# Re-ordering the first unit, the statistics, the mixture splits and the drain of a fused linear-attention and channel-mix kernel

### What does this kernel compute?

```python
xn = layernorm(x)
# attention without softmax, 16 heads of 16 channels
q, k, v, u = split(xn @ Wqkvu.T + bqkvu, 4)
q, k = lrpe(silu(q)), lrpe(silu(k))            # [t * cos(theta * n), t * sin(theta * n)]
o = einsum('bhmn,bhne->bhme', einsum('bhmd,bhnd->bhmn', q, k), v)
attn = (u * (layernorm(o) * ln_w + ln_b)) @ Wout.T + bout
# channel mix: x_prev is xn shifted by one token
xr = mu_r * xn + (1 - mu_r) * x_prev
xk = mu_k * xn + (1 - mu_k) * x_prev
ffn = sigmoid(xr @ W_r.T) * (relu(xk @ W_k.T) ** 2 @ W_v.T)
out = x + attn + ffn
```

### What does the change do?

No arithmetic is added or taken away but the warming matmuls at the start, which go from nine to eleven, four of them between the two halves' transposes. The first unit's second half is normalised behind the first half's high part. The layer norm's statistics of unit s + 2, instead of s + 1, are taken in turn s, behind the k-v sum; the norm of unit s + 1 comes ahead of the mixture's high part. The split of the mixing weights is cut in three, two of them in turn 1. In the drain, the mixture of the last unit starts in turn 7, and VectorE's and ScalarE's orders are laid anew; TensorE's order in the drain stays.

```diff
             rstd_x(1, 3, slice(0, T))
+            rstd_x(2, 4, slice(0, T))
             for s in range(1, U):
...
                 carry(s)
-                if s + 1 < U:
-                    rstd_x(s + 1, parts(s + 1), slice(0, T))
                 if c is not None:
...
                     rstd_o(c, 1)
+                if s + 2 < U:
+                    rstd_x(s + 2, parts(s + 2), slice(0, T))
             for c in range(TAIL, U):
...
 
-            def split_mix():
+            def split_mix(of, scale):
                 act.wait_ge(mix_loaded, 16)
-                nc.scalar.activation(mix_hi[:, 2], mix_raw[:, 2], ACT.Copy, scale=0.5).then_inc(mix_hi_ready, 1)
-                nc.scalar.activation(mix_hi[:, 0:2], mix_raw[:, 0:2], ACT.Copy).then_inc(mix_hi_ready, 1)
-                nc.scalar.activation(mix_hi[:, 3], mix_raw[:, 3], ACT.Copy).then_inc(mix_hi_ready, 1)
+                nc.scalar.activation(mix_hi[:, of], mix_raw[:, of], ACT.Copy, scale=scale).then_inc(mix_hi_ready, 1)
 
...
             norm_x(0, 1, (0, 1))
-            norm_x(0, 2, (2, 3))
             keep_xn(0, 1, first)
             high_xn(0, 1, first)
+            norm_x(0, 2, (2, 3))
             keep_xn(0, 2, second)
...
             keep_kv(0, 3)
+            keep_q(0, 0)
             norm_x(1, 3, range(T))
-            keep_q(0, 0)
             keep_q(0, 1)
-            keep_xn(1, 3, whole)
             keep_u(0, 0)
             keep_u(0, 1)
+            keep_xn(1, 3, whole)
             high_xn(1, 3, whole)
-            keep_rot(0)
             act.wait_ge(block_step, BLOCK_STEPS)
...
             nc.scalar.activation(turn[:, 0], turn_a[:, 1], ACT.Sin, bias=half_pi[:], scale=-1.0).then_inc(block_ready, 1)
-            split_mix()
-            keep_rot(1)
+            keep_rot(0)
+            split_mix(slice(0, 2), 1.0)
 
...
                 keep_kv(a, 2)
+                if s == 1:
+                    keep_rot(1)
                 scale_xr(g, 0)
...
                 scale_xr(g, 1)
-                high_xk(g)
                 if s + 1 < U:
                     norm_x(s + 1, parts(s + 1), range(T))
+                high_xk(g)
                 keep_q(a, 0)
...
                 keep_q(a, 1)
+                if s == 1:
+                    split_mix(2, 0.5)
+                    split_mix(3, 1.0)
                 high_xr(g)
...
                     high_xn(s + 1, parts(s + 1), whole)
+                else:
+                    scale_xk(F7, 0)
+                    scale_xk(F7, 1)
                 relu_k(g, 0)
...
             C4, C5, C6, C7 = range(TAIL, U)
-            scale_xk(F7, 0)
-            scale_xk(F7, 1)
             tanh_r(F6, TAIL, 0)
+            high_xk(F7)
             tanh_r(F6, TAIL, 1)
-            scale_kv(C5)
-            high_xk(F7)
             scale_xr(F7, 0)
             scale_xr(F7, 1)
+            scale_kv(C5)
             norm_o(C4, 0)
...
             affine(C4, 1)
-            norm_o(C5, 0)
             high_g(C4, U, 0)
             high_g(C4, U, 1)
+            norm_o(C5, 0)
             scale_kv(C6)
-            norm_o(C5, 1)
             relu_k(F7, 0)
             relu_k(F7, 1)
+            norm_o(C5, 1)
             square_k(F7, 0)
...
             aggr_x(0, 2, (2, 3))
-            dve.wait_ge(bk_hi_ready, 1)
-            nc.vector.tensor_tensor(bk_pair[32:64], b_k[32:64], bk_pair[32:64].bitcast(F32), ALU.subtract).then_inc(bk_ready, 1)
             dve.wait_ge(w_loaded[0], 16)
...
                                     ).then_inc(w_lo_ready, 1)
+            dve.wait_ge(bk_hi_ready, 1)
+            nc.vector.tensor_tensor(bk_pair[32:64], b_k[32:64], bk_pair[32:64].bitcast(F32), ALU.subtract).then_inc(bk_ready, 1)
+            low_xn(0, 1, first)
             dve.wait_ge(consts_loaded, 16)
             angle_product()
-            low_xn(0, 1, first)
+            low_xn(0, 2, second)
             angle_turns()
-            low_xn(0, 2, second)
             angle_remainder()
...
             ins.then_inc(mix1_ready, 1)
+            block_angles()
             dve.wait_ge(rot_ready, 2)
...
                 rotate_k(0, t)
-            block_angles()
             low_xn(1, 3, whole)
+            add_kv(0)
+            stats_x(2, range(T))
+            aggr_x(2, 4, range(T))
             dve.wait_ge(block_ready, 1)
             nc.vector.tensor_scalar(turn[:, 2], turn[:, 1], -1.0, None, ALU.mult).then_inc(block_neg, 1)
-            dve.wait_ge(block_ready, 2)
-            dve.wait_ge(block_neg, 1)
-            add_kv(0)
-            dve.wait_ge(mix_hi_ready, 1)
-            nc.vector.scalar_tensor_tensor(mix_lo[:, 2], mix_raw[:, 2], 0.5, mix_hi[:, 2].bitcast(F32),
-                                           ALU.mult, ALU.subtract).then_inc(mix_lo_ready, 1)
-            for i in (0, 1, 3):
-                dve.wait_ge(mix_hi_ready, 2 if i < 2 else 3)
-                nc.vector.tensor_tensor(mix_lo[:, i], mix_raw[:, i], mix_hi[:, i].bitcast(F32), ALU.subtract
-                                        ).then_inc(mix_lo_ready, 1)
-            dve.wait_ge(rot_t_ready, 2)
-            rotate_q(0, 0)
-            rotate_q(0, 1)
 
...
                     finish(c - 1, 1)
-                if s + 1 < U:
-                    stats_x(s + 1, range(T))
-                    aggr_x(s + 1, parts(s + 1), range(T))
+                if s == 1:
+                    dve.wait_ge(mix_hi_ready, 1)
+                    nc.vector.tensor_tensor(mix_lo[:, 0:2], mix_raw[:, 0:2], mix_hi[:, 0:2].bitcast(F32), ALU.subtract
+                                            ).then_inc(mix_lo_ready, 1)
                 rotate_k(a, 0)
...
                     stats_o(c, 0)
+                if s == 1:
+                    dve.wait_ge(rot_t_ready, 2)
+                    rotate_q(0, 0)
+                    rotate_q(0, 1)
                 mix_xr(g)
...
                 rotate_k(a, 3)
+                if s == 1:
+                    dve.wait_ge(mix_hi_ready, 2)
+                    nc.vector.scalar_tensor_tensor(mix_lo[:, 2], mix_raw[:, 2], 0.5, mix_hi[:, 2].bitcast(F32),
+                                                   ALU.mult, ALU.subtract).then_inc(mix_lo_ready, 1)
+                    dve.wait_ge(mix_hi_ready, 3)
+                    nc.vector.tensor_tensor(mix_lo[:, 3], mix_raw[:, 3], mix_hi[:, 3].bitcast(F32), ALU.subtract
+                                            ).then_inc(mix_lo_ready, 1)
                 low_xr(g)
...
                     low_xn(s + 1, parts(s + 1), whole)
+                else:
+                    mix_xk(F7)
                 low_ka(g, 0)
...
                 add_kv(a)
+                if s + 2 < U:
+                    stats_x(s + 2, range(T))
+                    aggr_x(s + 2, parts(s + 2), range(T))
                 if f is not None:
...
             C4, C5, C6, C7 = range(TAIL, U)
-            mix_xk(F7)
+            turn_kv(C5)
+            stats_o(C4, 0)
             finish(C4 - 1, 0)
             finish(C4 - 1, 1)
-            turn_kv(C5)
+            stats_o(C4, 1)
             low_xk(F7)
-            stats_o(C4, 0)
-            stats_o(C4, 1)
             mix_xr(F7)
...
             stats_o(C5, 0)
-            low_xr(F7)
             for j in range(C):
...
             turn_kv(C6)
+            low_xr(F7)
             add_x(F6)
...
             low_ka(F7, 1)
-            stats_o(C6, 0)
             for j in range(C):
                 gate_u(C5, j)
+            stats_o(C6, 0)
             for j in range(C):
...
 
+            def keep_warm(n):
+                for i in range(n):
+                    nc.tensor.matmul(kv_ps[:, i % 4 * P:(i % 4 + 1) * P], ident, ident, start=True, stop=True)
+
             def project_kv(u):
...
                     proj_kv(u, t)
+                    if u == 1 and t == 1:
+                        pe.wait_ge(rot_t_ready, 1)
+                        turn_rot(1)
 
             pe.wait_ge(consts_loaded, 16)
-            for i in range(9):
-                nc.tensor.matmul(kv_ps[:, i % 4 * P:(i % 4 + 1) * P], ident, ident, start=True, stop=True)
+            keep_warm(7)
             turn_xn(0, (0, 1))
+            keep_warm(4)
             turn_xn(0, (2, 3))
...
             proj_qu(q_ps[1], Q0 + P, q_proj)
-            pe.wait_ge(xn_t_ready, 2)
-            turn_xn(1, range(T))
             proj_qu(u_ps[0], U0, u_proj)
...
             proj_qu(u_ps[1], U0 + P, u_proj)
+            pe.wait_ge(xn_t_ready, 2)
+            turn_xn(1, range(T))
+            gather_kv(0)
             pe.wait_ge(xn_t_ready, 3)
             turn_rot(0)
-            gather_kv(0)
-            pe.wait_ge(rot_t_ready, 1)
-            turn_rot(1)
 
...
                 if s == 1:
-                    pe.wait_ge(mix_lo_ready, 4)
+                    pe.wait_ge(mix_lo_ready, 1)
                 g = F6 if s == U - 1 else f
...
                 pe.wait_ge(relu_ready, 2 * f + 2)
+                if s == 1:
+                    pe.wait_ge(mix_lo_ready, 2)
                 mix_v(f, 0)
...
                 if c is not None:
```

(1 more changed line is left out.)

### What does the profiler show before the change?

The page is one execution under the profiler, slowest core; times in us unless marked ns, Lnnn a source line. Parts: engine busy times, 40 slices in busy tenths (PEclk is TensorE's granted clock), DMA queues, the critical chain, the costliest instruction groups (busy, mean ns, idle before and its releaser), DMA issues.

```text
span 284.1 us, 4994 instructions
## 1 busy us (share of the span) xinstructions
PE 258.5 (91%) x1730; PEld 215.0 (76%) x1730; DVE 217.7 (77%) x481; ACT 192.6 (68%) x347; POOL 43.0 (15%) x66
## 2 busy tenths in 40 slices
PE   2699977997999799999999999999999998589975
PEld 2587856886888688988888888888898887378953
DVE  3884797569659779887788799777777899739873
ACT  2677967839936983899198946897359846476560
POOL 2311022003002000420024002400012005303110
PEclk9979997999999999999999999999999999979997
DMA  7603103100400110020032003000120012010211
GB/s 238 269 7 107 44 1 107 43 2 0 148 2 0 74 78 0 2 74 2 0 148 66 13 2 139 10 2 0 74 77 1 2 74 76 0 73 2 76 74 74
DMA packets 4488, 15.50 MB, mean 55 GB/s; under 512 B 496, under 2 KB 624, under 8 KB 4336
## 3 DMA queue, kind: packets, MB, share of 16 engines
q1 hardware_dynamic: 4176, 14.68, 14.2%
q10 hardware_dynamic: 288, 0.50, 0.7%
HBM read 10.99 MB, written 4.19 MB: 53 GB/s over the span
## 4 chain that ended last, share of the span: by engine, by line
PE 70%; DVE 12%; ACT 8%; issue 4%; POOL 3%; DMA 1%; ACTq 0%; DVEq 0%; POOLq 0%
PE ch_ps L927 28%; PE tok_ps L911 12%; PE ch_ps L920 12%; PE tok_ps L974 7%; PE kv_ps L960 4%; ACT x_in L305 3%; PE turn_ps L899 3%; PE turn_ps L985 2%; DVE stats L560 1%; DMA x_in<-x_tm 1%; DVE xn_lo L740 1%; PE tok_ps L914 1%; DVE xk_mix L697 1%; DVE stats L580 1%; DVE q_rot L643 1%
## 5 line engine op out<-in xcount | busy, mean ns | idle before, releaser
L326 ACT ACTIVATE k_sb<-tok_ps 128x256 f32<-128x256 f32 x32 | 12.3, 385 | 36.2 <-PE tok_ps L914 36.1
L268 POOL TENSOR_TENSOR rstd<-ve,neg_half 128x2 f32<-128x2 f32 x16 | 18.3, 1143 | 86.0 <-DVE nmr L588 86.0
L260 POOL TENSOR_TENSOR rstd<-ve,neg_half 128x4 f32<-128x4 f32 (+1 forms) x9 | 11.1, 1236 | 130.5 <-DVE nmr L572 130.5
L911 PE MATMUL tok_ps<-w_hi,xn_hi 128*128 128x512 f32 x64 | 25.9, 405 | 1.3 <-DVE xn_lo L593 1.3
L920 PE MATMUL ch_ps<-xn_hi,w_hi 128*128 128x512 f32 x64 | 26.8, 418 | 0.0
L911 PE MATMUL tok_ps<-w_lo,xn_hi 128*128 128x512 f32 x64 | 25.9, 405 | 0.0
L911 PE MATMUL tok_ps<-w_hi,xn_lo 128*128 128x512 f32 x64 | 25.8, 403 | 0.0
L920 PE MATMUL ch_ps<-xn_hi,w_lo 128*128 128x512 f32 x64 | 25.8, 402 | 0.0
L920 PE MATMUL ch_ps<-xn_lo,w_hi 128*128 128x512 f32 x64 | 25.7, 402 | 0.0
L637 DVE TENSOR_TENSOR k_rot<-k_sb,rot 128x512 f32<-128x512 f32 x32 | 21.2, 685 | 2.0 <-ACT k_sb L326 1.2
L392 ACT ACTIVATE z_th<-tok_ps,nmr,rstd 128x256 f32<-128x256 f32 x28 | 14.3, 566 | 10.9 <-POOL nmr L270 10.9
(11 more groups left out here) (131 smaller groups left out, 692.0 us busy)
## 6 DMA issues: line engine op xcount, KB each, us to landing
y<-x_cm SPq DMA_DIRECT2D x8, 512.0 KB, 3.9
x_in<-x_tm SPq DMA_DIRECT2D x7, 512.0 KB, 3.3
out<-y SPq DMA_DIRECT2D x7, 512.0 KB, 2.6
q_rot<-w_qkvu SPq DMA_DIRECT2D x2, 512.0 KB, 6.2
q_rot<-w_mix SPq DMA_DIRECT2D x1, 1024.0 KB, 8.6
x_in<-x_tm SPq DMA_DIRECT2D x2, 256.0 KB, 4.3
out<-y SPq DMA_DIRECT2D x2, 256.0 KB, 2.0
rows<-bias_rows ACTq DMA_DIRECT2D x1, 256.0 KB, 5.0
```

Source lines behind the costliest of these rows:

```text
L268: nc.gpsimd.tensor_tensor(rstd2[:, at], ve2[:, at], neg_half[:, at], ALU.pow).then_inc(rstd2_ready, 1)
L326: nc.scalar.activation(k_sb[:, t], tok_ps[t % 2][:, 0:D], ACT.Silu).then_inc(k_ready, 1)
L911: nc.tensor.matmul(tok_ps[t % 2][:], x_parts[xp][:, c, t * P:(t + 1) * P], w_parts[wp][:, c, K0:K0 + 2 * D], start=c == 0 and (xp, wp) == ...
```

### How fast was the old version?

| | before |
|---|---|
| median of 3 runs (lowest to highest) | 286.7 us (286.66 to 287.03) |
| the profiled execution's own time | 285.84 us |
| span of the profile | 284.1 us |
| TensorE matmul busy | 258.5 us, 91% |
| VectorE busy | 217.7 us, 77% |
| ScalarE busy | 192.6 us, 68% |
| GpSimd busy | 43.0 us, 15% |
| mean granted TensorE clock | 0.975 of full speed |

### Did it help?

Run time went down by 4.0%.

| | before | after |
|---|---|---|
| median (lowest to highest), 4 runs each | 286.68 us (286.44 to 287.03) | 275.5 us (274.03 to 275.98) |
| ratio after to before | | 0.960, 95% interval 0.9561 to 0.964 |
| the profiled execution's own time | 285.84 us | 275.98 us |
| span of the profile | 284.1 us | 274.2 us |
| TensorE matmul busy | 258.5 us | 255.2 us |

The change made the kernel 11.2 us faster by the medians. The two profiles differ by 9.9 us: the one of before lay 0.8 us under its median, the one of after 0.5 us over it.

The account below looks back on a forecast made before the run. TensorE carries 70% of the chain of waits, so only its gaps in the first three units and the drain can be won: 3.5 + 1.2 + 1.5 + 3.0 - 0.5 = 8.7 us faster, 278.0 us, range 273.5 to 283.0.

Parts of the forecast that it names:

- the order by halves: Unit 0, the first unit by halves: priced at nothing, as the second transpose still stands ahead of the projection.
- The drain: Unit 4's second output mix waits 3.3 us for the relu, plus 1.5 us slow matmuls; 3 of 4.8 us counted.
- a wait counted as gone: Unit 1: TensorE's 3.5 us wait for the normalised input was to vanish entirely.
- the credit to the statistics: Unit 1: statistics a unit earlier, with the norm ahead of the mixture's high part, were to remove the 3.5 us wait.
- The half clock behind the wait: Unit 1, behind the 3.5 us gap: six matmuls at 0.63 instead of 0.40 us, about 1.2 us to win back.
- Units 2 and 3: The norm starts sooner there, worth 1.5 us of the other waits for the normalised input.
- The value gate: Statistics now ahead of the value gate, which releases the second output mix: 0.5 us lost on unit 5, none elsewhere.
- the first units: Gains forecast ahead of the fourth unit: 3.5 us wait, 1.2 us half clock, 1.5 us units 2 and 3; 6.2 us.

### Why was the prediction right, and where its steps missed?

**Main cause.** The kernel went from 286.68 to 275.5 us because TensorE, which bounds it, lost gaps in two places, as the start of its closing twelve matmuls shows, counted from its first matmul in one trace of each kernel. In the drain, the old orders of ScalarE and VectorE put back alone delayed these matmuls by 4.0 us (278.98 us). In units 1 to 3, three old orders put back together (the statistics at the head of each turn, the norm behind the mixture's high part, the first q rotation and all weight splits ahead of turn 1) delayed them by 5.0 us (281.03 us); the norm's place alone by 2.35 us (279.75 us). With the 0.4 us of the four warming matmuls between unit 0's transposes and the -0.3 us of the order by halves that is 9.1 of the 9.7 us by which these matmuls moved. The other 0.6 us were not taken apart; a wait of 0.47 us ahead of unit 1's transposes, which the change moves behind the u projection, is gone after it, and no run put that back. The forecast of 278.0 us named both places; it came out 2.5 us too long.

**The drain: right about the swap, not about its clock, 3.0 against 4.0 us.** The prediction held that the second output mix of unit 4 waits 3.3 us for a relu that stands behind a norm on ScalarE, with 1.5 us of half clock behind it, and counted 3.0 of these 4.8 us, as the norm put back is needed soon after. With the relus of the last unit back behind the norm of unit 5's second half, and nothing else, the wait was 3.45 us again, but the closing matmuls came only 1.8 us later: the transpose right behind the mix needs the norm that the relu now overtakes, and waits 1.58 us for it after the change. So the 1.8 us that the prediction took off for this norm were about right. What it had too low lies between the kernel with this swap put back and the one with the whole drain put back: 0.4 us ahead of the mix, which it did not count, and 1.85 us behind it, where it counted 1.5 us of half clock. The granted clock there was 1.00 in the first and 0.50 in the second, so the half clock does not come with the relu's wait alone, which is about as long in both (3.45 and 3.26 us); in the second TensorE had waited 0.90 us more just ahead of it, for VectorE's low part of unit 4's gated output, whose high part stood behind another norm on ScalarE. That this is why the clock fell was not tried by itself and is not shown.

**Unit 1: the steps that failed are a wait counted as gone, and the credit to the statistics.** The prediction took the 3.5 us wait in unit 1 as gone because the statistics of unit 2 are taken a unit earlier and the norm stands ahead of the mixture's high part. The wait fell to 1.17 us, not to zero. Before, ScalarE's norm stood behind its high part, that behind VectorE's mixture, that behind the k rotation, the statistics and the first q rotation. Putting the norm's place back alone gave a wait of 2.10 us and 279.75 us; putting back the norm, the statistics, the rotation and the splits, 3.43 us and 281.03 us. After the change the norm starts when ScalarE has done its evacuations and scalings (38.34 us), 4 us behind the end of GpSimd's part of the statistics; what is left of the wait, 1.17 us, is the end of that norm of 2.08 us.

Taking the statistics a unit earlier earned nothing here: with them back at the head of each turn, and all else as changed, the wait was 1.17 us again and the kernel took 274.42 us, not longer than the change. But that does not mean that they may come late. In that kernel they still started at 29.97 us, against 29.88 us with the change and 36.36 us before, because the rotation and the splits no longer stood ahead of them. With these put back too, GpSimd's part of the statistics ended only at 39.36 us, 1.0 us after the changed kernel's norm had started, so by that row the norm's new place alone would not have brought the wait down to 1.17 us. Either move, that of the statistics or that of the rotation and the splits, may bring them forward by itself; only the first was undone alone, so what the second is worth stays open.

The half clock behind the wait the prediction had right in kind, and low in size: from the start of the transposes behind the wait to that of the mixture's first product lay 5.27 us before and 3.70 us after, 1.6 us less where 1.2 were counted.

The Trainium skill, page "TensorE: Matmul & The Clock Gate", Part 1 ("Wait — 56ns, not 53.3ns?"), gives 426.7 ns and 215.7 ns from start to start for 512 columns at 1.2 and 2.4 GHz. The trace agrees at the low level (0.43 us, behind the wait before) and shows somewhat more at the high one (0.23 us, after).

**Units 2 and 3: 1.5 against 1.9 us.** The two waits for the normalised input went from 1.56 us each to 0.61 and 0.62 us. The norm's place alone explains it: with the norm put back behind the high part, both were 1.56 us to the hundredth.

**Unit 0: priced at nothing, right about the order, wrong about the rest.** The order by halves indeed earned nothing (put back, 275.04 us, and the closing matmuls 0.3 us earlier). But the prediction overlooked that the granted clock before was 0.50 of full speed from 14 to 17 us, and that the four warming matmuls between the transposes would hold it at 1.00. In the trace without them it was 0.53 again and the projections took 1.55 us longer; the closing matmuls moved by 0.43 us, since TensorE then no longer waited 0.58 us for the weights' low part. In the times (276.25 us) this gain is not shown. With the three orders of units 1 to 3 put back, the transposes of unit 3 still start 0.84 us earlier than before, counted from the first matmul; that is what unit 0 gave, its moved transposes among it.

**The value gate: 0.5 against 0.5 us.** The statistics taken ahead stand before the value gate on VectorE, for which the second output mix waits. In turn 5 that mix then waits 0.34 us, and with the statistics back at the head of each turn the closing matmuls came 0.52 us earlier. So taking the statistics a unit earlier had a cost and no gain that a trace shows; the times, 274.42 and 275.5 us with intervals that overlap, do not tell the two kernels apart.

**Sum.** For the first units 6.2 us were forecast; the three orders put back gave 4.97 us, in which the gate's 0.52 us are returned, so they earned 5.5 us, and unit 0 0.8 us; for the drain 3.0 were forecast and 4.0 measured, for the gate -0.5 and -0.5. That the first units came out near their forecast is luck in part: two misses cancel, 3.5 for 2.3 us of wait in unit 1 and nothing for 0.8 us in unit 0. The medians differ by 1.3 us more than the two profiled executions do, since these lay on opposite sides of their medians.

### What carries over to other kernels?

When an engine's wait ends a chain of several orders (here norm, high part, mixture, statistics, rotation), price the cut that makes the waiting instruction independent of the chain, and ask which of several moves brings a link forward: a second move of the same link, as of the statistics here, may earn nothing and still cost where it lands. A swap that lets one consumer go first is worth its wait less what the next instruction has to wait for the thing that was overtaken. And read the granted clock by stretches of a few microseconds ahead of a forecast: the gaps of TensorE can cost twice, once as waits and once behind them.

### What did the runs show of the hardware?

The same small GpSimd instruction took very different times. Its multiply of 128x2 numbers took 0.20 to 0.22 us in most places of the drain and 2.49 us in one, which lies in the chain of waits. GpSimd's timeline and VectorE's beside it, after the change:

```profile
234.89 0.22 POOL L270 TENSOR_TENSOR nmr<-nmr,rstd 128x2 f32<-128x2 f32 x1
...
239.24 2.49 POOL L270 TENSOR_TENSOR nmr<-nmr,rstd 128x2 f32<-128x2 f32 x1
```

```profile
239.31 1.23 DVE L719 TENSOR_TENSOR xr_lo<-xr_mix,xr_hi 128x1024 fp32r<-128x1024 f32 x1
240.44 1.23 DVE L734 TENSOR_TENSOR y<-y,x_in 128x1024 f32<-128x1024 f32 x1
241.58 1.41 DVE L749 SCALAR_TENSOR_TENSOR y<-ch_ps,const,y 128x512 f32<-128x512 f32 x2
```

Before the change it took 1.34 us in the same place. After it, the long one began just ahead of two VectorE instructions with two SBUF inputs and ended at 241.73 us, when VectorE had gone over to one that reads PSUM. The Trainium skill, page "GPSIMD Engine Reference", section "1. Specifications", says that GpSimd shares its SBUF interfaces with VectorE and contends with VectorE instructions that have two SBUF inputs. The trace agrees in where the long one lies; no run here took that VectorE work away, so the cause is not shown.

The closing twelve matmuls took 4.59 us after the change and 3.05 us with the four warming matmuls undone, behind waits of 1.92 and 1.90 us. The chain of waits of either kernel:

```profile
266.33 4.59 PE ch_ps L937 x12
```

```profile
267.22 3.05 PE ch_ps L937 x12
```

The granted clock of the first fell to half within them, that of the second did not. So 1.5 us of the end hung on the clock behind a wait of 1.9 us. This may be part of why the times of one kernel spread over 2 us: the shortest execution after the change, 274.03 us, had a mean clock of 0.998, the other three (275.10 to 275.98 us) of 0.992 to 0.994. Only one of them was traced, so it is not shown. The Trainium skill, page "TensorE: Matmul & The Clock Gate", Part 1, says of the start of a kernel that the number of matmuls at the low clock varies from run to run of the same kernel. These two traces show a like difference at the end, between two kernels that are alike in the drain.
